# Two layers of graph attention with 8-bit masks: eight mask places split five to three, and earlier release of the sign places

**Profile.** How to read it: one execution, slowest core, us unless ns; L and a number is a source line. 1 busy time by engine, 2 the same in 40 slices (tenths; PEclk the granted TensorE clock), 3 DMA queues, 4 the chain that set the end, 5 groups by cost and what they waited for, 6 DMA issues and landing times.

```text
span 2910.9 us, 143649 instructions
## 1 busy us (share of the span) xinstructions
PE 2525.0 (87%) x68140; PEld 2436.8 (84%) x68140; DVE 2331.9 (80%) x3350; ACT 2193.9 (75%) x1411; POOL 56.6 (2%) x92
## 2 busy tenths in 40 slices
PE   4699889978999889998799888998889988898985
PEld 3599889978899789988799878998789988897985
DVE  2578878877888788886898977888778877897886
ACT  1568768767887588875888768887589867996895
POOL 0000000000000000000000000000000000000000
PEclk9799999999999999999999999999899999999997
DMA  5833232003510054101440024300251000110110
GB/s 123 105 39 55 39 54 47 18 17 56 117 40 32 3 99 88 40 18 25 111 61 33 18 46 97 54 32 18 46 111 40 18 18 33 61 47 3 47 47 31
DMA packets 47420, 144.61 MB, mean 50 GB/s; under 512 B 4208, under 2 KB 5872, under 8 KB 38640
## 3 DMA queue, kind: packets, MB, share of 16 engines
q0 software_dynamic: 17408, 33.56, 12.9%
q1 hardware_dynamic: 29424, 101.86, 10.0%
HBM read 218.76 MB, written 17.30 MB: 81 GB/s over the span
## 4 chain that ended last, share of the span: by engine, by line
PE 43%; DVE 27%; ACT 17%; issue 10%; DMA 2%; SPq 0%; DVEq 0%; POOL 0%; ACTq 0%; POOLq 0%
PE bank L361 35%; ACT L L468 13%; DVE G L722 8%; DVE L L714 5%; PE bank L334 5%; DVE st L678 3%; ACT X L437 2%; DVE V L613 1%; PE bank L326 1%; DVE X L705 1%; PE bank L347 1%; DMA stage<-in_adj_dram 1%; DVE FE L607 1%; DVE X L673 1%; DVE F L573 1%
## 5 line engine op out<-in xcount | busy, mean ns | idle before, releaser
L468 ACT ACTIVATE L<-sB,sd 128x2048 int8<-128x2048 f32 x1024 | 1980.1, 1995 | 237.0 <-PE bank L361 198.3
L361 PE MATMUL bank<-V,G 128*128 128x65 f16 x32768 | 1143.3, 195 | 132.9 <-DVE G L722 86.3
L361 PEld LDWEIGHTS bank<-V,G 128*128 128x128 fp8e4 x32768 | 1089.6, 99 | 142.6 <-DVE G L722 91.1
L361 PE MATMUL bank<-V,L 128*128 128x65 f16 x32768 | 1142.9, 195 | 73.9 <-DVE tt L640 37.9
L361 PEld LDWEIGHTS bank<-V,L 128*128 128x128 fp8e4 x32768 | 1102.7, 99 | 97.6 <-issue 82.5
L714 DVE SCALAR_TENSOR_TENSOR L<-L,M 128x1024 int32<-128x1024 int32 x512 | 625.1, 1221 | 356.2 <-ACT L L468 354.8
L722 DVE SCALAR_TENSOR_TENSOR G<-M,L 128x1024 int32<-128x1024 int32 x512 | 624.0, 1219 | 0.0
L334 PE MATMUL bank<-Wx,XT 128*128 128x264 f32 x1024 | 276.7, 408 | 41.2 <-DVE sd L575 27.7
L404 ACT ACTIVATE XT<-bank 128x512 f32<-128x512 f32 x128 | 74.7, 595 | 280.6 <-PE bank L326 280.6
L334 PEld LDWEIGHTS bank<-Wx,XT 128*128 128x128 f32 x1024 | 185.2, 196 | 76.9 <-DVE sd L575 34.7
L607 DVE TENSOR_TENSOR FE<-F,E 128x1040 f32<-128x1040 f32 x128 | 158.4, 1238 | 6.1 <-ACT E L416 3.9
(11 more groups left out here) (65 smaller groups left out, 615.6 us busy)
## 6 DMA issues: line engine op xcount, KB each, us to landing
sB<-s_rows SPq DMA_DIRECT2D x64, 1024.0 KB, 5.0
stage<-in_adj_dram POOLq DMA_DIRECT2D x64, 512.0 KB, 8.7
X<-in_x_dram SPq DMA_DIRECT2D x8, 2048.0 KB, 11.0
out_dram<-X SPq DMA_DIRECT2D x8, 2048.0 KB, 12.2
s_rows<-sT SPq DMA_DIRECT2D x16, 32.0 KB, 2.6
X<-in_L_gnn_W_dram SPq DMA_DIRECT2D x2, 128.0 KB, 2.2
Wx<-in_L_gnn_W_dram SPq DMA_DIRECT2D x2, 128.0 KB, 2.2
bx<-in_L_gnn_b_dram SPq DMA_DIRECT2D x1, 128.0 KB, 3.2
```

Of the source, the lines that this page charges most:

```text
L361: last = pe.matmul(o, weights(buf, slot, i, r), V[:, n % 2, t, 2 * q + part, :], start=t == 0 and i % PER_BANK == 0 and part == 0, stop=t ...
L468: last = act.activation(L8[:, slot % RING, :].bitcast(I8).rearrange("p (i r) -> p i r", r=2)[:, :, r], sB[:, n % 2, :], ACT.Sign, bias=sd[ ...
```

**Starting point.**

| | before |
|---|---|
| median of 3 executions | 2913.46 us (2909.22 to 2925.19) |
| the profiled execution: time, span | 2912.82 us, 2910.9 us |
| TensorE matmul busy | 2525.0 us (87%) |
| VectorE busy | 2331.9 us (80%) |
| ScalarE busy | 2193.9 us (75%) |
| mean granted TensorE clock | 0.956 |
| chain that ended last | PE 43%, DVE 27%, ACT 17%, issue 10%, DMA 2% |

**Computes.**

```python
f = (x @ W.T + b).reshape(B, N, H, c)                 # layer 1: x @ W
s_src, s_dst = einsum(f, a_src), einsum(f, a_dst)     # [B, N, H]
logits = leaky_relu(s_src[:, :, None] + s_dst[:, None], 0.2)
probs = softmax(where(adj == 1, logits, -inf), axis=2)
out = einsum('bijh,bjhc->bihc', probs, f)
x = layernorm(x + out)                                # layer 1: x + elu(out)
```

**Change tried.**

`L8` gets five places and `G8` three; together they are still eight. ScalarE writes the signs of slot s once the L matmuls of slot s-5 (`l_used`) and the G mask of slot s-5 (`g_ready`) are done, no longer waiting for the G matmuls. VectorE, ahead of writing G of slot s, now waits itself for the G matmuls of slot s-3 (`pair_done`).

```diff
--- before.py
+++ after.py
@@ -30,7 +30,7 @@
     J = T // 2
     GROUPS = T // 2
     WORDS = N // 2
-    RING = 4
+    RING, G_RING = 5, 3
     PER_BANK = 512 // CE
     BANKS = -(-T // PER_BANK)
     U0 = BANKS
@@ -156,7 +156,7 @@
         stage = sb("stage", [P, 2, 2, N], F8)
         M = sb("M", [P, J, WORDS], I32)
         L8 = sb("L8", [P, RING, WORDS], I32)
-        G8 = sb("G8", [P, RING, WORDS], I32)
+        G8 = sb("G8", [P, G_RING, WORDS], I32)
         X = sb("X", [P, 3, T, D])
         XT = sb("XT", [P, 2, K, 2 * P])
         F = sb("F", [P, 2, T, H, CE])
@@ -350,7 +350,8 @@
                         last.then_inc(s["mask_transposed"], 1)
 
                 def weights(buf, slot, i, r):
-                    return buf[:, slot % RING, i * P // 2:(i + 1) * P // 2].bitcast(F8)\
+                    place = slot % (G_RING if buf is G8 else RING)
+                    return buf[:, place, i * P // 2:(i + 1) * P // 2].bitcast(F8)\
                         .rearrange("p (i r) -> p i r", r=2)[:, :, r]
 
                 def block_sum(n, slot, r, i, q):
@@ -463,7 +464,8 @@
                         if p == 0:
                             act.wait_ge(sB_dma[n % 2], 16 * (n // 2 + 1))
                         if slot >= RING:
-                            act.wait_ge(s["pair_done"], slot - RING + 1)
+                            act.wait_ge(s["l_used"], slot - RING + 1)
+                            act.wait_ge(s["g_ready"], slot - RING + 1)
                         for r in range(2):
                             last = act.activation(
                                 L8[:, slot % RING, :].bitcast(I8).rearrange("p (i r) -> p i r", r=2)[:, :, r],
@@ -719,7 +721,9 @@
                     b = UNIT[slot // J][0]
                     dve.wait_ge(s["l_ready"], slot + 1)
                     dve.wait_ge(s["mask_ready"], inserted[0])
-                    dve.scalar_tensor_tensor(G8[:, slot % RING, :], M[:, slot % J, :], bit_word(b),
+                    if slot >= G_RING:
+                        dve.wait_ge(s["pair_done"], slot - G_RING + 1)
+                    dve.scalar_tensor_tensor(G8[:, slot % G_RING, :], M[:, slot % J, :], bit_word(b),
                                              L8[:, slot % RING, :], ALU.bitwise_and, ALU.bitwise_xor)\
                         .then_inc(s["g_ready"], 1)
                     uppered[0] += 1
```

**Estimate beforehand.** Matmuls were the nearest limit (2525.0 us busy), with time lost in a TensorE, ScalarE, VectorE loop. Gains of 43, 9 and ten times 1.5 us, some 65 in sum, gave 2850 us, 2795 to 2895 us 8 times in 10.

**Effect.** Faster: a run takes 0.56% less time than it did.

| | before | after |
|---|---|---|
| median | 2914.11 us (8 runs) | 2899.80 us (2893.89 to 2905.50, 8 runs) |
| ratio after / before | | 0.9944, 95% interval 0.9926 to 0.9961 |
| profiled execution: time, span | 2912.82, 2910.9 us | 2900.34, 2898.5 us |
| TensorE matmul busy | 2525.0 us | 2521.8 us |
| VectorE, ScalarE busy | 2331.9, 2193.9 us | 2326.3, 2177.2 us |

The account below looks back on a forecast made before the run.

Parts of the forecast that it names:

- Every new condition is implied by an old one: At the waits of ScalarE's signs and VectorE's G: each new condition already followed from an old one; no size given.
- the new wait ahead of G: VectorE before G of a slot: asks for the same matmuls as before, without the sign passes behind them.
- The rival: Extra waits, one per engine in 512 slots, cost 0.05 us each: 26 us, about 2939 us; chance of slower 0.03.
- About 4 us of sign work leaves the loop: Loop of TensorE, ScalarE's signs, VectorE's L and G: about 4 us of sign work leaves it, no computation removed.
- Half of TensorE's 86.3 us of waits for G go: TensorE waiting for VectorE's G: half of 86.3 us goes, 43 us.
- A quarter of the 35.9 us that TensorE waits for VectorE's evictions ahead of transposes go: TensorE waiting for VectorE's evictions before transposes: a quarter of 35.9 us goes, 9 us.
- Ten slowed groups of matmuls regain 1.5 us each: TensorE matmuls after idle time: about ten of 39 slowed groups regain 1.5 us each.
- Copies of transposed X, three slots behind the transposes, still hold ScalarE: ScalarE's copies standing three slots behind: still hold ScalarE, part of the time that stays; no size given.

**Why the prediction was right in direction and wrong in size.**

Forecast were 2850 us (2795 to 2895), measured 2899.8 us, 14 us below the kernel before and not 64. The main cause: the change loosened a limit on ScalarE's lead (how far its signs run ahead of their use) that had a second one just behind it. ScalarE runs its instructions in a fixed order, and in it the elu's exponential, the norm's logarithm and the softmax exponentials stand one slot or none behind the VectorE side jobs that feed them. Once ScalarE no longer waited for places (198.3 us before, 53.9 after), it reached these jobs sooner and waited there: its waits ahead of them and of the copies of transposed X rose from 440.4 to 582.2 us, by 141.8 where the wait for places had fallen by 144.4. With the change kept and the jobs fed by VectorE (not the copies) put one slot later in ScalarE's order, the kernel took 2826.8 us for 2899.8; with the copies too, 2811.9.

Perfetto Trace Analysis in the Trainium skill (Tensor Engine Instruction) says that ScalarE, VectorE and GpSimd are strict first-in first-out. The trace agrees: in the changed kernel ScalarE waited 3.42 us to start the norm's logarithm at 1047.87 us, and the signs behind it ran only after it; moving the jobs in its order was worth 88 us.

- **Every new condition is implied by an old one, so nothing gets later.** The direction was right, and so was the reading of the new wait ahead of G: VectorE idled 0.0 us there. The rival, extra waits that cost 0.05 us each and give 2939 us, is refuted: the ratio is 0.9944 (0.9926 to 0.9961). Its 0.05 us came from no row, and no run shows the price of one wait.
- **About 4 us of sign work leaves the loop from TensorE over ScalarE and VectorE back.** This step failed in what it was taken to mean, and it is the step that failed first. The sign work left the loop over the places, but the same engines are tied by a second loop: VectorE's side job, ScalarE's job on it, the next signs, VectorE again. The prediction read the 198.3 us of waits for places and took them as lead gained; apart from the copies, it didn't look at ScalarE's other waits, 159.8 us for VectorE in the same trace (262.3 us after), nor ask which of them would come last once the places were free.
- **Half of TensorE's 86.3 us of waits for G go (43 us).** This term was the largest and the most mis-sized: 12.3 us went, 74.0 stayed. Six waits of 3.76 us, 22.6 us before and after, stand behind VectorE's own norm of 16 tiles (5.26 us ahead of L and G), where no sign was late. Seven waits behind ScalarE's norms of 16 tiles stayed too, 30.8 us before and 31.5 after, as ScalarE came to them with no more lead: one was 3.75 us before and 4.36 after. The others fell from 33 to 20 us. With all side jobs one slot later the seven came to 13.5 us, the six to 18.5 and the whole sum to 41.3 us, 45 less than before, which is about what the prediction had given to the change alone.
- **A quarter of the 35.9 us that TensorE waits for VectorE's evictions ahead of transposes go (9 us).** None went: 35.8 us.
- **Ten slowed groups of matmuls regain 1.5 us each (15 us).** Matmul busy time fell by 3.2 us and the mean granted clock stayed, 0.956 and 0.957. The prediction took all of the 39 waits for G as followed by slowed matmuls. In the trace 20 of them were followed by 64 matmuls in 2.17 or 2.18 us, not slowed; 14 whole groups of 64 were slowed (2.67 to 3.70 us), and after the change there were 14 again (2.63 to 3.70 us). With all side jobs later busy time was 2499.3 us, 26 below before. It doesn't follow this one wait alone: without the change and with the jobs fed by VectorE one slot later, TensorE waited 77.2 us for G and was busy for 2516.8 us.
- **Copies of transposed X, three slots behind the transposes, still hold ScalarE.** They did, 319.9 us, but not the limit that mattered most: with the copies alone one slot later the kernel took 2903.9 us, no better than the changed kernel.
- **What the parts did.** With four and four places and only the earlier release the ratio was 0.9946 (0.9924 to 0.9968), so the fifth sign place gave nothing measurable; six sign places, with room made by writing one exponential over its input, gave 0.9932 (0.9913 to 0.9951).

There was as much to gain from earlier signs as the prediction looked for: with every sign pass cut to half the columns (half of the signs left out) the changed kernel took 2814.3 us. And the change was not idle: with the exponentials, logarithms and norms one slot later it was worth 51 us (2877.6 without it, 2826.8 with it), and with all side jobs later the old places and wait gave 2967.6 us, as copies then came late (TensorE waited 82.8 us for them), against 2811.9.

Still open: which of the three kinds of job (elu, norm, softmax factors) costs most, and whether the fifth sign place is needed once the side jobs stand later; neither was tried apart. The second limit was shown by moving the jobs; how it makes 88 us of the single waits was not added up.

**What to carry to other kernels.**

A freed wait was worth only the distance to the next one of the same engine: before pricing such a wait, list all of the engine's waits and ask where it will stop when the first is gone. Look too at which job of which engine stands ahead of each long wait: 22.6 of the 86.3 us priced here were VectorE's own norms. With orders fixed at build time, the slot distance between a job and what feeds it limits the lead as the number of buffers does, and the two belong together. Here the earlier release alone gave 14 us, the later slots of the jobs fed by VectorE alone 37, both 87, and with the copies later too 102; all side jobs later without the earlier release lost 54. And a sum of waits is not time: with the copies alone one slot later VectorE's wait for signs fell from 302.1 to 163.2 us, and the kernel gained nothing.

**What was not expected of the hardware.**

Idle time of TensorE can cost twice: from the kernel before to the one with all side jobs later its waits for G fell by 45 us, and its busy time for the same 68140 matmuls fell by 26 us (2525.0 to 2499.3) at a mean granted clock of 0.964 for 0.956. In the trace before, 64 matmuls took 2.17 us at a granted clock of 1.00 (2.4 GHz); TensorE then idled for 3.75 us, and the next 64 took 3.70 us at 0.50 (1.2 GHz). Not every wait does this: with all side jobs later, 64 matmuls behind a wait of 1.58 us took 2.17 us at 1.00, and with the jobs fed by VectorE later, of six waits of 3.08 us three were followed by 64 matmuls in 2.17 us and three by 64 in 3.36 to 3.70 us.

The exponential after the norm's logarithm started 1.32 us after the logarithm's end (1048.08 to 1049.40 us), with a table load between:

```profile
1048.10 1.28 ACT L432 ACT_TABLE_LOAD   x1
```

ScalarE: Activation LUTs in the Trainium skill (What ACT_TABLE_LOAD costs) gives about 1283 ns for the load, with which the trace agrees, and about 2.66 us for every switch to another set with its drain. Here the measurement differs and decides: the switch took 1.32 us from the end of one activation to the start of the next.
